# Causal mask of the first attention layer: from TensorE products to an affine choice on GpSimd

## What was changed

For the keyed scores the mask products are left out, and so is their table. After ScalarE has written the exponentials of a head, GpSimd sets those of masked pairs to zero in `probs` with `affine_select`: one instruction for the diagonal blocks of key blocks 0, 1 and 2 (3 x 128 columns, at 0, 512 and 1024), one for that of block 3 (128 columns, at 896). GpSimd does so for head n - 1 behind the split of head n + 2. The sums wait for the new semaphore `clipped` in place of `probs_ready`. The mask of the first scores (L1417) stays.

```diff
+        diagonals = sorted(at for at, _ in key_at.values())
+        even = [at for at in diagonals if at % S == 0]
+        odd = [at for at in diagonals if at % S]
+        CLIPS = 1 + len(odd)
...
                     for k, at in UNITS_T[u]:
-                        pe.matmul(psB[:, u, at:at + (TB - k) * P],
-                                  k_stack[0:ROWS + PARTS, n % KEEP, k * P:(k + 1) * P],
-                                  q_stack[0:ROWS + PARTS, n % KEEP, k * P:S], start=True, stop=False)
-
-                        last = pe.matmul(psB[:, u, at:at + P], core.identb[:, :], causal_t[:, :],
-                                         start=False, stop=True)
+                        last = pe.matmul(psB[:, u, at:at + (TB - k) * P],
+                                         k_stack[0:ROWS + PARTS, n % KEEP, k * P:(k + 1) * P],
+                                         q_stack[0:ROWS + PARTS, n % KEEP, k * P:S], start=True, stop=True)
                     last.then_inc(keyed_done, 1)
...
-                        pe.wait_ge(probs_ready, head(b, (g + 1) * PER) * NU)
+                        pe.wait_ge(clipped, head(b, (g + 1) * PER) * CLIPS)
...
+                def clip_probs(b, n):
+
+                    pool.wait_ge(probs_ready, (head(b, n) + 1) * NU)
+                    blocks = probs[:, n % PSLOTS, :].rearrange("p (j c) -> p j c", c=P)
+                    rows = blocks[:, 0:even[-1] // P + 1:TB, :]
+                    pool.affine_select(rows, rows, [[0, len(even)], [1, P]], ALU.is_ge, nothing, base=0,
+                                       channel_multiplier=-1).then_inc(clipped, 1)
+                    for at in odd:
+                        row = probs[:, n % PSLOTS, at:at + P]
+                        pool.affine_select(row, row, [[1, P]], ALU.is_ge, nothing, base=0,
+                                           channel_multiplier=-1).then_inc(clipped, 1)
+
+                nothing = pool.to_reg(0.0)
                 for n in range(SCORES):
                     split_maxima(0, n)
                 for b in range(B):
...
                         if exists(b, n + SCORES):
                             split_maxima(b, n + SCORES)
+                        if head(b, n) >= 1:
+                            clip_probs(b - (n == 0), (n - 1) % H)
+                clip_probs(B - 1, H - 1)
...
-                c(dve.tensor_copy(causal_t[:, :], w["causal_t"]))
```

More of the change, by code:

```diff
@@ L1251, in layer0_attn @@
         k_rows = nc.dram_tensor("L0a_k_rows", (2, H, PARTS, DH, S), BF16, kind="Internal").ap()
-        causal_t = sb("causal_t", [P, P], BF16)
         v = [sb("v_even", [P, TB, H, 32]), sb("v_odd", [P, TB, H, 32])]
@@ L1268, in layer0_attn @@
         (setup, values_laid, filled, rotating, rot_ready, leading, left, q_parted, k_parted, rows_written, scores_done,
-         max_ready, max_split, max_turned, max_rows, keyed_done, probs_ready, inv_ready, added) = (
+         max_ready, max_split, max_turned, max_rows, keyed_done, probs_ready, clipped, inv_ready, added) = (
             sem(n) for n in (
                 "setup values_laid filled rotating rot_ready leading left q_parted k_parted rows_written scores_done "
-                "max_ready max_split max_turned max_rows keyed_done probs_ready inv_ready added").split())
+                "max_ready max_split max_turned max_rows keyed_done probs_ready clipped inv_ready added").split())
         emptied = [sem("emptied_even"), sem("emptied_odd")]
         stacked = [sem("stacked_even"), sem("stacked_odd")]
-        SETUP = 4
+        SETUP = 3
         SPLIT = 4
@@ L1281, in layer0_attn @@
         key_at = {k: (unit_at[u] + at, (TB - k) * P) for u in range(NU) for k, at in UNITS_T[u]}
+        diagonals = sorted(at for at, _ in key_at.values())
+        even = [at for at in diagonals if at % S == 0]
+        odd = [at for at in diagonals if at % S]
+        assert even == [S * j for j in range(len(even))]
+        CLIPS = 1 + len(odd)
         def bank(b, use):
```

## The program it belongs to

```python
# first layer: B = 4 sequences of S = 512 tokens, 16 heads of width 8
q, k = rope(x @ wq), rope(x @ wk)            # v = x @ wv
scores = einsum('hbqd,hbkd->hbqk', q, k) / sqrt(8)
scores = where(tril(ones(s, s)), scores, -inf)
attn = softmax(scores, axis=-1)
x = x + einsum('hbqk,hbkd->hbqd', attn, v) @ wo
```

## The kernel as it stood

| | |
|---|---|
| time, median of 3 runs (lowest to highest) | 1801.6 us (1801.11 to 1803.38) |
| the profiled execution: its own time / its span | 1805.18 us / 1803.4 us |
| keyed scores, first to last | 56.0 us to 292.9 us of the span |
| 100 to 200 us: TensorE / VectorE / ScalarE / GpSimd busy | 84.00 / 60.18 / 59.24 / 23.69 us |
| 200 to 300 us: the same | 85.88 / 56.35 / 63.71 / 22.48 us |
| granted TensorE clock, 30 to 100 / 100 to 200 / 200 to 300 us | 0.75 / 0.97 / 1.00 |
| mask products of the keyed scores (L1442) | 256, mean 226 ns in the records |
| all products of the sums (L1474): TensorE's idle time before them | 1.0 us in all |

### Profiler output for the unedited kernel

One profiled execution on the slowest core, in us unless ns is written; L12 is line 12 of the kernel. 1 busy time (PEld: TensorE's weight loads), 2 busy tenths in 40 slices (PEclk: granted clock), 3 DMA queues, 4 the chain that ended last, 5 costly groups with the idle time before them and its releaser, 6 DMA issues. The chain is left out here.

```text
span 1803.4 us, 29535 instructions
## 1 busy us (share of the span) xinstructions
PE 1423.9 (79%) x10333; PEld 1000.7 (55%) x10333; DVE 1039.8 (58%) x3013; ACT 810.4 (45%) x1783; POOL 367.4 (20%) x554
## 2 busy tenths in 40 slices
PE   2778896898999888978999999987983436954297
PEld 1445453465666666746667676666971215832187
DVE  4656653788776777533545555553226965455643
ACT  1456664466556665525556556544641113311110
POOL 1222221543332324100000000042054410011130
PEclk8799998899999999989999999997996658975599
DMA  4142222100000000004000000022653000020110
GB/s 123 49 155 75 70 53 84 26 22 22 22 22 1 22 22 22 1 1 161 1 1 1 1 1 1 1 68 87 174 161 152 0 1 0 1 71 9 32 30 25
DMA packets 58158, 79.94 MB, mean 44 GB/s; under 512 B 8052, under 2 KB 46494, under 8 KB 56094
## 3 DMA queue, kind: packets, MB, share of 16 engines
q1 hardware_dynamic: 55198, 72.28, 13.7%
q0 software_dynamic: 2816, 5.77, 1.1%
HBM read 53.53 MB, written 17.04 MB: 39 GB/s over the span
## 5 line engine op out<-in xcount | busy, mean ns | idle before, releaser
L1589 DVE TENSOR_REDUCE L0a_neg_max<-L0a_psA 128x1 f32<-128x512 f32 (+3 forms) x256 | 109.2, 485 | 75.9 <-PE L0a_psA L1417 72.5
L1388 ACT ACTIVATE arena<-L0a_psB 128x512 f32<-128x512 f32 (+1 forms) x192 | 90.8, 524 | 56.3 <-PE L0a_psB L1442 56.2
L2434 PE MATMUL L0f_psR<-arena,L0f_hT 128*128 128x512 f32 x192 | 104.9, 646 | 14.1 <-ACT L0f_hT L2308 11.1
L2248 POOL TENSOR_TENSOR L0f_qk<-L0f_qk,L0f_part 128x512 f32<-128x512 f32 x64 | 81.0, 1266 | 151.7 <-DVE L0f_part L2516 151.7
L1790 ACT ACTIVATE L1a_probs<-L1a_psS,L1a_neg_max 128x512 f32<-128x512 f32 (+3 forms) x128 | 67.2, 528 | 71.2 <-DVE L1a_neg_max L2019 71.2
L1414 PE MATMUL L0a_psA<-L0a_k_stack,L0a_q_stack 96*128 96x512 bf16 (+3 forms) x256 | 68.2, 318 | 31.6 <-DMA L0a_k_stack<-L0a_k_rows 21.5
L2505 DVE TENSOR_REDUCE L0f_norms<-L0f_squares 128x8 f32<-128x512 f32 x64 | 43.7, 683 | 76.6 <-ACT L0f_squares L2313 76.5
L1885 PE MATMUL L1a_psS<-L1a_xT,L1a_proj 128*128 128x512 f32 (+3 forms) x256 | 85.0, 454 | 0.0
L1438 PE MATMUL L0a_psB<-L0a_q_stack,L0a_k_stack 99*128 99x512 bf16 (+3 forms) x256 | 66.7, 313 | 18.0 <-ACT L0a_q_stack L1380 17.8
L2255 POOL TENSOR_TENSOR L0f_qk<-L0f_qk,L0f_inv_norm 128x512 f32<-128x512 f32 x64 | 65.3, 1042 | 71.1 <-DVE L0f_inv_norm L2538 71.1
L1910 PE MATMUL L1a_psO<-L1a_probsT,L1a_proj 128*128 128x512 f32 (+3 forms) x256 | 78.0, 449 | 0.9 <-ACT L1a_probsT L1797 0.9
(11 more groups left out here) (534 smaller groups left out, 3747.2 us busy)
## 6 DMA issues: line engine op xcount, KB each, us to landing
arena<-in_L1f_up SPq DMA_DIRECT2D x46, 258.0 KB, 2.6
arena<-in_L3f_gate_up SPq DMA_DIRECT2D x4, 1536.0 KB, 12.4
L0a_q_rows<-L0a_parts SPq DMA_DIRECT2D x36, 128.0 KB, 2.4
L0a_q_stack<-L0a_q_rows SPq DMA_DIRECT2D x48, 96.0 KB
L0a_k_stack<-L0a_k_rows SPq DMA_DIRECT2D x48, 96.0 KB
L0f_v_over<-L0f_v SPq DMA_DIRECT2D x8, 520.0 KB, 5.8
L0f_v_over<-L0f_v SPq DMA_DIRECT2D x8, 390.0 KB, 3.8
arena<-in_L1a_qkv SPq DMA_DIRECT2D x1, 3072.0 KB, 10.4
```

Source lines behind the costliest of these rows:

```text
L1388: act.activation(probs[:, n % PSLOTS, unit_at[u]:unit_at[u] + unit_width_t(u)], psB[:, u, 0:unit_width_t(u)], ACT.Exp).then_inc(probs_read ...
L1589: last = dve.tensor_reduce(neg_max[:, n % 2, i:i + 1], psA[:, m % 2, at:at + (i + 1) * P], AX, ALU.max, negate=True)
L2248: pool.tensor_tensor(at, at, part[:, n % 2, :], ALU.add).then_inc(added_swapped, 1)
L2434: last = pe.matmul(ps, hT[:, t * P:(t + 1) * P], w["wqkv"][:, l, "qkv".index(kind), :], start=True, stop=True)
```

## Measured

Change in run time: +0.49%.

The changed kernel takes 1811.16 us (median of 4 runs, 1809.22 to 1814.83) against 1802.12 us before (median of 4, 1801.11 to 1803.38). The ratio is 1.0049 with a 95% interval of 1.0027 to 1.0071: 9 us slower, with 5 to 13 us inside the interval. The profiled execution took 1809.22 us, its span is 1807.5 us.

The account below looks back on a forecast made before the run. The prediction took TensorE, the busiest engine, and its program order to set the pace; 17 us of stalls less 12 us gained made about 5 us slower, 1806 us, 8 times in 10 within 1796 to 1816.

Parts of the forecast that it names:

- The new wait: TensorE's sums wait for GpSimd's clip behind a split: seven stalls of about 2.3 us, 16 us, plus 1 us at the end.
- a step to spare: The sums of a sequence's first two head groups come late enough after their clips that they would not stall.
- The clip's duration: GpSimd's two new instructions for a head were estimated at 0.8 to 1.4 us, likely 1.1 us.
- GpSimd's load alone: GpSimd is busy less than a quarter of the time, so its added work by itself was said to cost nothing.
- I count 12 us as gained: Gain on TensorE from dropping four mask products a head, cut from 14.6 us because some steps would wait for VectorE.
- The product's slot on TensorE: A mask product is recorded with 0.22 us, but the product behind it on TensorE starts 0.06 us later.
- The way to the other side: Other engines run ahead during stalls, half is recovered next step, all 14.6 us gained: about 1796 us; faster by over 0.2%: 0.28.
- the full 14.6 us: TensorE time saved by dropping the mask products, about 0.23 us a head over 64 heads, with nothing lost to waits.
- the 17 us that the prediction put on the order: Cost of GpSimd clipping behind the split: seven stalls of TensorE's sums, 16 us, and 1 us for the last sums.

## Looking back

### Why the prediction was right in direction and what it left out

The main cause of the slowdown is the place of the clip (the two `affine_select` instructions of a head) in GpSimd's program: behind a split of row maxima whose input comes only at the end of TensorE's step. TensorE stood 16.0 us in seven waits for it. With the two exchanged, so that GpSimd clips head n - 1 before it splits the maxima of head n + 2, and nothing else changed, the kernel took 1796.0 us where the changed kernel takes 1811.2 us, and it is faster than the kernel before, which took 1801.6 us beside it.

- **The new wait was right in mechanism, number and size.** The prediction said that the sums of heads 8 to 11 and 12 to 15 would stall behind split and clip, seven times 2.3 us, 16 us, and the last sums 1 us. The trace has seven waits of 16.0 us in all, at most 2.4 us, and 1.7 us at the end. The sums of the first two groups of a sequence, said to have a step to spare, did not wait.
- **The clip's duration was a bit high, and it hardly mattered.** Foretold 1.1 us a head, measured 0.85 us on the mean. At the end of step 12 of the third sequence TensorE stood 2.25 us: 1.27 us until the split ended, 0.83 us for the clips, and 0.15 us until the sums started, which the prediction had not counted and which makes up for a part of the shorter clip.
- **GpSimd's load alone was right to be put at nothing.** The kernel without masks and clips took 1796.2 us, the one with the clips in the better order 1796.0 us; the intervals leave room for some 5 us either way.
- **The term "I count 12 us as gained" was mis-sized.** With the mask products gone and no clip, the kernel gained 5.8 us (2.5 to 9.0); the last keyed product came 7.9 us earlier in its trace. The product's slot on TensorE, 0.06 us, was no mistake: the last three keyed products of a step and the start of the sums are 0.42 us apart in the trace without masks and were 0.60 us with three masks between. But two waits grew by 2.3 us each (for ScalarE's rows from 17.8 to 20.1 us, for VectorE's maxima from 7.7 to 10.0 us), and time at half clock went from 6.8 to 17.0 us. That TensorE came sooner to what it has to wait for is the likely reason of the first; it is read from one trace of each kernel and was not tested. The second is not the missing products alone: with the clips first it was 10.2 us, with just as few products.
- **The clock was left out.** The prediction counted a stall as its own length. Behind most of the stalls TensorE went on at half clock: 27.2 and 20.4 us of it between 70 and 280 us in two executions, where it was 6.8 us before. With 18 products put into each stall, whose result is overwritten, the clock stayed up (6.8 and 3.4 us at half clock), and the kernel took 1804.4 us beside 1811.9 us for the changed one on the same chip; against the kernel before, ratio 1.0019 beside 1.0050.
- **The way to the other side came by half.** It said that half of each stall is recovered in the next step and that the full 14.6 us are gained. The recovery is there: with the stalls filled and the clock up, the last keyed product starts at 294.0 and 295.1 us, and with the clips first at 287.1 us, so seven stalls of 16 us made the layer 7 to 8 us later (9 to 10 against the kernel without clips, 284.9 us). The waits for VectorE's maxima and for key rows by DMA were 19.8 us in all with the clips first and 12.2 us in one of the two traces with the stalls filled. What did not come is the gain, 5.8 us and not 14.6, and the clock took a part of the recovery away again.

The sum, in whole times: the missing products give 6 us, the order costs 14 us (from ratio 0.9973 to 1.0049), of which some 5 us are the clock and the rest, 8 to 9 us, the standing itself. That is 8 to 9 us slower, as measured. So the 17 us that the prediction put on the order lie near the 14 us measured partly by luck: it counted the stalls in full, of which half came back, and left out the clock. The single terms carry intervals of two to five microseconds on either side, so the split between standing and clock is good to a few microseconds only. The cost of the clip measured with the masks kept, 20 us (14 to 26), is larger than the 14 us (some 8 to 19) found without them; the intervals overlap, and whether there is a difference stays open.

### What to carry to other kernels

When work moves to an idle engine, don't ask only whether that engine has room, but what stands ahead of the work in its program: an engine that works through its program in order, as GpSimd did here, passes on the lateness of what it does first, and moving two calls past each other was worth some 14 us here, more than twice the 5.8 us that the missing products gave. Put work whose input is ready ahead of work that waits, above all where the busiest engine waits for it. And a stall of TensorE is not simply its length: a part comes back where later waits become shorter (here about half of 16 us), and a part is added where the work behind it runs at half clock (here some 5 us). Work taken from TensorE between waits on others comes back only in part.

### What the runs showed of the hardware

- TensorE's clock fell to half, 1.2 GHz, behind six of the seven waits (2.25 to 2.38 us each) in one execution of the changed kernel and behind four in another; at one such place the sums that take 2.36 us at full clock took 4.49 us. The same place with products put into the wait kept 2.4 GHz. The Trainium skill, "TensorE: Matmul & The Clock Gate", section "Part 1: The HAM clock gate", says that the clock has just these two levels and goes by how busy TensorE has been of late; the granted clock of 0.50 or 1.00 in the windows within these stretches agrees.
- Not every such wait brought the fall: in the first of these executions the granted clock stayed at 1.00 behind the 2.25 us at the end of step 12 of the third sequence, and the sums took 2.36 us; in the second they took 3.74 us there, behind a wait of the same length.
- An affine choice in place on GpSimd took 536 ns for 384 columns of f32 and 313 ns for 128, which is 0.87 ns for a column more ((536 - 313) / 256).
- GpSimd's new work did not slow VectorE's reductions from PSUM (690 ns for 512 columns, 691 ns before). An addition of two SBUF tiles on VectorE, at most 693 ns before, took up to 918 ns after. The Trainium skill, "SBUF — State Buffer", section "SBUF: two separate sides", says that VectorE instructions with two SBUF inputs and GpSimd instructions that read SBUF exclude each other, and that the one that starts first goes through. The trace agrees: six of the eight additions ran beside a clip. Three began after the clip's first instruction and took 0.91 to 0.92 us in place of 0.69, and the clip's second instruction 0.74 us in place of 0.29; three began before it, took 0.69 us, and that instruction took 0.85 us, where its median is 0.52. Two additions fell outside the clips. One pair of each kind, from the changed kernel:

```profile
75.34 0.52 POOL L1552 TENSOR_SCALAR_AFFINE_SELECT arena<-arena 128x384 f32<-128x384 f32 x1
75.49 0.91 DVE L1588 TENSOR_TENSOR L0a_rot<-L0a_rot,L0a_part 128x512 f32<-128x512 f32 x1
82.43 0.69 DVE L1588 TENSOR_TENSOR L0a_rot<-L0a_rot,L0a_part 128x512 f32<-128x512 f32 x1
82.66 0.85 POOL L1552 TENSOR_SCALAR_AFFINE_SELECT arena<-arena 128x384 f32<-128x384 f32 x1
```
